# Throwaway identity products on TensorE in the front and in two attention steps

### What is the reference?

```python
x = x + conv_attention(group_norm(x))      # q, k: 250 channels, v: 128; alpha = sigmoid(q.k), o = v @ alpha
t = tokens(x)
t = t + attention(layer_norm(t))           # 8 heads of 16, softmax over the 256 tokens of an image
n = layer_norm(t)
t = t + swiglu(n, sw1, sw2, sw3) + sum over the 4 best of 16 experts e of weight[e] * swiglu(n, w1[e], w2[e], w3[e])
```

### Which lines change?

A helper `busy` multiplies the 128 x 128 identity with itself into a PSUM bank and nothing reads the product. Nine such products stand ahead of and behind the first product of the front, eight ahead of the first queries and keys of the convolution, and eight behind the attend products of steps 0 and 1 (`min(FFN_AT)` is 2). The wait for the identity moves ahead of the wait for the sums.

```diff
         @block.tensor
         def _(pe):
-            pe.wait_ge(g_const, 1)
+            def busy(count, to):
+
+                for _ in range(count):
+                    pe.matmul(to[:, 0:P], ident[:], ident[:], start=True, stop=True)
+
+            pe.wait_ge(g_const, 2)
+            busy(6, bank[5])
             pe.wait_ge(d_sum, 1)
             pe.matmul(bank[0][:, 0:B], group_mean[:], stat[:, 0, :], start=True, stop=True).then_inc(p_gm, 1)
-            pe.wait_ge(g_const, 2)
+            busy(3, bank[5])
             pe.wait_ge(s_wqk, 32)
...
             for b in range(B):
+                if b == 0:
+                    busy(8, bank[5])
                 pe.wait_ge(d_gn, b + 1)
...
                 attend(i)
+                if i < min(FFN_AT):
+                    busy(8, bank[4])
                 if "qk" in at:
                     values(at["qk"])
```

### What does the profiler show before the change?

One profiled execution on the slowest core, in us unless ns is written; L12 is line 12 of the kernel. 1 busy time (PEld: TensorE's weight loads), 2 busy tenths in 40 slices (PEclk: granted clock), 3 DMA queues, 4 the chain that ended last, 5 costly groups with the idle time before them and its releaser, 6 DMA issues.

```text
span 514.8 us, 12481 instructions
## 1 busy us (share of the span) xinstructions
PE 473.7 (92%) x4487; PEld 450.3 (87%) x4488; DVE 201.4 (39%) x562; ACT 148.3 (29%) x344; POOL 139.8 (27%) x331
## 2 busy tenths in 40 slices
PE   4996778998996999999999999999999999999997
PEld 4884566877885889999999999999999999999996
DVE  3244547766874322332332233233233323233322
ACT  2524323343323222232232223223223222213221
POOL 5216021331233502223132222123322222232230
PEclk9996769999999799999999999999999999999999
DMA  4999900000000101161611117966111658811103
GB/s 124 414 380 354 343 23 17 23 22 6 18 23 22 36 17 16 21 175 21 178 21 21 15 25 225 283 175 191 20 20 15 183 175 264 255 26 17 19 10 88
DMA packets 48198, 55.08 MB, mean 107 GB/s; under 512 B 4371, under 2 KB 42798, under 8 KB 47662
## 3 DMA queue, kind: packets, MB, share of 16 engines
q1 hardware_dynamic: 41224, 49.93, 29.9%
q0 software_dynamic: 6928, 4.82, 6.8%
q10 hardware_dynamic: 22, 0.00, 0.0%
HBM read 40.29 MB, written 14.45 MB: 106 GB/s over the span
## 4 chain that ended last, share of the span: by engine, by line
PE 67%; DMA 17%; DVE 8%; issue 4%; POOL 1%; ACT 1%; POOLq 0%; SPq 0%; DVEq 0%
PE bank L985 16%; DMA sums_by_token<-yout,row_u 14%; PE lg L978 10%; PE lg L979 10%; PE bank L978 4%; PE bank L979 4%; PE bank L1078 3%; PE bank L1017 2%; PE lg L1039 2%; PE lg L1059 2%; PE bank L1005 2%; PE bank L1006 2%; DMA xin<-rows_by_expert 1%; DMA wk_raw<-in_L_conv_Wk_dram 1%; PE bank L965 1%
## 5 line engine op out<-in xcount | busy, mean ns | idle before, releaser
L978 PE MATMUL lg<-xT,wb 128*128 128x128 f32 x656 | 127.2, 275 | 1.1 <-ACT xT L563 1.1
L979 PE MATMUL lg<-xT,wb 128*128 128x128 f32 x656 | 126.8, 275 | 0.0
L522 ACT ACTIVATE silu<-lg 128x512 f32<-128x512 f32 x88 | 52.6, 597 | 225.5 <-PE lg L979 225.5
L985 PE MATMUL bank<-wb,hid 128*128 128x128 f32 (+1 forms) x902 | 107.5, 275 | 0.0
L775 DVE TENSOR_TENSOR hid<-silu,lg 128x512 f32<-128x512 f32 x88 | 60.1, 687 | 118.6 <-ACT silu L522 114.1
L985 PEld LDWEIGHTS bank<-wb,hid 128*128 128x128 f32 (+1 forms) x902 | 103.9, 192 | 0.0
L978 PEld LDWEIGHTS lg<-xT,wb 128*128 128x128 f32 x656 | 99.5, 192 | 1.6 <-ACT xT L563 1.3
L979 PEld LDWEIGHTS lg<-xT,wb 128*128 128x128 f32 x656 | 99.5, 192 | 0.0
L436 POOL DMA_INDIRECT sums_by_token<-yout,row_u x41 | 64.2, 1565 | 86.8 <-DVE yout L876 78.7
L876 DVE TENSOR_SCALAR yout<-bank,w_cur 128x128 f32<-128x128 f32 x41 | 14.4, 351 | 106.0 <-PE bank L985 60.9
L979 PE MATMUL bank<-xT,wb 128*128 128x128 f32 (+1 forms) x246 | 47.4, 274 | 0.0
(11 more groups left out here) (206 smaller groups left out, 548.5 us busy)
## 6 DMA issues: line engine op xcount, KB each, us to landing
wb<-in_L_ffn_w_dram SPq DMA_DIRECT2D x32, 682.5 KB
wb<-in_L_ffn_w_dram SPq DMA_DIRECT2D x16, 640.0 KB
rows_by_expert<-zk SPq DMA_DIRECT2D x4, 2080.0 KB, 13.4
xin<-rows_by_expert SPq DMA_DIRECT2D x42, 65.0 KB, 1.8
sb<-in_L_ffn_sw_dram SPq DMA_DIRECT2D x2, 682.5 KB
wb<-in_L_ffn_w_dram SPq DMA_DIRECT2D x16, 42.5 KB
sums_by_token<-yout,row_u POOLq DMA_INDIRECT x41, 3.3
sb<-in_L_ffn_sw_dram SPq DMA_DIRECT2D x1, 640.0 KB
```

Source lines behind the costliest of these rows:

```text
L522: return act.activation(silu[0:rows, chunks[0]:chunks[-1] + 1, :].rearrange("p k t -> p (k t)"), GA[k][0:rows, :], ACT.Silu)
L978: pe.matmul(GA[k][0:rows, at:at + P], u1[:, c0:c0 + rows], rhs, start=True, stop=True)
L979: ins = pe.matmul(GB[k][0:rows, at:at + P], u2[:, c0:c0 + rows], rhs, start=True, stop=True)
L985: ins = pe.matmul(YP[:, 0:C], hid[0:rows, c, :], dn[0:rows, c, :], start=(c == 0), stop=(c == FULL))
```

### What were the times without the change?

| what | value |
|---|---|
| time, median of three runs | 514.45 us (513.82 to 516.05) |
| profiled execution: its own time, its span | 516.56 us, 514.8 us |
| TensorE matmul busy in the span | 473.7 us (92%) |
| VectorE, ScalarE, GpSimd busy | 201.4, 148.3, 139.8 us |
| TensorE's share of the chain that ended last | 67% |
| granted clock 10-15, 15-20 us | 1.00, 1.00 |
| granted clock 40-45, 45-50, 50-55, 55-60 us | 0.82, 0.50, 0.66, 1.00 |
| granted clock 60-65, 65-70, 70-75, 75-80 us | 0.52, 0.80, 0.55, 0.77 |
| TensorE busy in 10-15, 40-45, 60-65, 70-75 us | 4.38, 1.92, 4.06, 3.39 us of 5 |

### What happened to the run time?

Run time stayed within half a per cent, down by 0.37%.

The changed kernel took 512.79 us, the median of 20 runs (510.20 to 516.22), against 514.87 us for the kernel before (20 runs, 512.45 to 516.94). The ratio is 0.9963, with a 95% interval of 0.9945 to 0.9981, which is 1.9 us less (1.0 to 2.8). The profiled execution took 513.65 us, with a span of 511.8 us (514.8 before). These are single executions, and the one before lay 1.7 us above the median of its kernel, so the 3.0 us between the two spans are more than the gain.

What follows compares the result with a forecast made beforehand. The prediction took TensorE, at half speed for long stretches, as the chain's main engine where the change acts. Its terms, -2.0 + 1.0 - 2.7 + 0.7 = -3.0 us, were to pass through to the end: 511.4 us, range 507 to 516.

Steps and rivals of the forecast that it cites:

- The front: Ahead of the convolution: queries and keys of two images at full speed gain 3.1 us, eight products cost 1.1; minus 2.0 us.
- the 0.3 us that it put on three of the nine products: Front: after six products fitting the wait for the first product, the next three cost some 0.3 us.
- Step 0: Before step 0's projection: eight products, 1.7 us, stand where TensorE idles 0.75 us; plus 1.0 us.
- Step 1: Clock holds through step 1: attend halves return 1.7 us, scores 1.0, minus 2.7 us; its products cost plus 0.7 us.
- The rival: Clock not up earlier; half-speed bursts of 3.4 us delay the projection by 1.0 and 2.4 us; near 518 us; slower 0.16.

### Why was the prediction nearly right, and by which terms?

The main cause of the gain is the front: dense work on TensorE ahead of the convolution's queries brings the engine to full speed before them, or earlier in them than in the kernel before. With the front's 17 products alone the kernel's ratio to the kernel before was 0.9944 (interval 0.9921 to 0.9967), with the 16 products of the attention steps alone 0.9989 (0.9973 to 1.0004), with all of them 0.9963 (0.9945 to 0.9981), which is 1.9 us. In all six traces of kernels with products in the front the first logits start 0.65 to 2.56 us earlier than in the kernel before, 1.40 us on the mean of these single executions; with the step products alone it is 0.07 us.

- **The total.** The forecast was 511.4 us, 3.0 us less, with a range of 507 to 516. Measured were 512.79 us. The direction and the range held; the gain was about two thirds of the forecast, and it lies within 0.5%, where the forecast gave the larger chance to more. That the profiled execution was 2.95 us ahead at step 2's attend, close to the sum's 3.0, is luck: 0.65 us came from the front, 1.65 from a stretch that was not in the forecast, and 0.65 from the steps.
- **The front, forecast at minus 2.0 us: right in its mechanism, mis-sized.** The queries and keys of two images were to run at full speed behind eight products of 1.7 us at full speed. In the profiled execution the nine early products did raise the clock, and the variance product started 1.06 us earlier; but the clock fell again near 9.7 us, at the end of the bias products of one row and one column (8.27 to 9.75 us). The eight products then took 3.41 us, so the front gave 0.65 us. A second trace of the same kernel gave 2.14 us, and the front's 17 products alone 0.85 us, where the clock came up only inside the eight products. The forecast took it that a clock once raised would hold up to the queries. Its sum also left out the 0.3 us that it put on three of the nine products.
- **Step 0, forecast at plus 1.0 us for products longer than the idle time: about right.** The eight products took 1.98 us, forecast at 1.7. The lead over the kernel before shrank from 2.30 us at its attend to 1.48 us at the logits behind it (61.38 us before, 59.90 after), a loss of 0.8 us.
- **Step 1, forecast at minus 2.7 us for logits and attend at full clock: this step failed.** In the profiled execution the logits took 1.15 us instead of 2.09, but the attend halves took 1.94 and 1.59 us, for the clock fell near 61 us in spite of the products; in the second trace the logits took 2.09 us as well. With the step products alone the halves took 1.89 and 1.95 us and the projection of step 1 came 0.43 us later than before. What the products returned there came one step later, where step 2's transposed logits took 1.17 us instead of 2.09. From step 0's attend to step 2's attend the four traces with step products took 25.19 to 26.83 us, 25.70 on the mean, and the four without 23.74 to 25.84, 24.98 on the mean; the forecast had a gain of 1.0 us there. So the step products returned about what they cost, 4 us of TensorE's time, and these traces show no gain from them. The term itself was a little too large as well: the two halves took 1.94 and 1.74 us before and take 1.08 and 1.06 at full speed, so they could give back 1.5 us, forecast at 1.7.
- **What closed the sum in the profiled execution was not forecast at all.** Between the first logits and step 0's attend, where nothing was added, it won 1.65 us, because the half-speed stretch there was shorter: the granted clock was 0.73 over 45 to 50 us, where the kernel before had 0.50. The second trace of the same kernel won 1.35 us there, and so did the kernel with the front's eight products alone. The three other kernels with products in the front won 0.20 us at most.
- **The rival, slower because the products themselves run at half speed and delay the projections: not seen in the steps.** The forecast had it at 518 us, with bursts of 3.4 us; with 0.75 and 1.05 us of idle time such bursts would delay the projections by 2.6 and 2.4 us, so about 519.5 us by its own figures. In the steps the bursts ran at full speed or nearly (2.05 to 2.19 us in four traces). The products ahead of the queries did run at half speed for most of their time in three traces (3.24 to 3.62 us), with little lost: in the kernel without these eight the first queries took 2.07 us, at half speed themselves.

On the clock the Trainium skill, in the page "TensorE: Matmul & The Clock Gate", section "What's actually happening", says that the window by which the clock gate judges activity is free-running and does not reset when a kernel starts. The two traces of the changed kernel agree: the same first queries took 1.81 us in one and 1.03 us in the other.

What stays open: whether the step products cost a little. The front's products alone read 0.9944 and the whole change 0.9967 on the same chip, but the intervals overlap, and the medians are 0.3 us apart (513.05 and 513.36). It is open too whether an earlier front makes the shorter half-speed stretch after it more frequent, or whether it only fell so in three of the six traces; a mean lead of 1.40 us at the first logits leaves about 0.5 us of the measured 1.9 to it, an estimate.

### What carries over to other kernels?

Throwaway products can pay where the engine idles ahead of a long unbroken run of its own work, since they move the slow start into waiting time; here, with products in the front, the first logits came 0.65 to 2.56 us earlier. In short gaps of a chain the products have to earn back what they exceed the idle time by. Here eight of them took 1.98 us at full speed in 0.75 us of idle time, the clock still fell by the end of the next attend, and they returned about their own cost. Where a gain hangs on the clock, one trace is one draw: compare two traces of the same kernel before a stretch is put down to the change.

### What did the runs show of the hardware that was not expected?

The granted clock in the record can read 1.00 where the engine is at half speed: in the kernel before it reads 1.00 from 5 to 20 us, while the first four query instructions took 2.07 us and later ones of the same shape 1.03. The prediction had read that much; what it did not have is that the mis-reading lies ahead of the first recorded fall in every trace here. The kernel before has its first recorded fall only at 43 us, the changed kernel at 9.7 us, and its first twelve added instructions took 2.93 us at a recorded 1.00, where sixteen take 2.05 at full speed. The Trainium skill, in the page "TensorE: Matmul & The Clock Gate", section "Seeing it yourself", says that clock events in the record have been seen to be unreliable on trn2; here the durations decide.

The point at which the same front reaches full speed differs from one execution to the next. Judged by the durations, in the two traces of the changed kernel it lies in the first queries (14.97 us, 1.81 us long) and inside the products ahead of them (11.12 us, 3.31 us long). The times of one kernel spread as well: 510.20 to 516.22 us in 20 runs of the changed kernel, three times the gain that was measured.
